# Attention scores from two row halves side by side, with ScalarE, TensorE, VectorE and GpSimd steps put in another order

## The chip, the cores and the metric

The kernel runs on one core of one Trainium2 chip. The core has five engines that run their own instruction streams and meet only at semaphores: TensorE (PE in the profile; its weight loads are shown apart as PEld), VectorE (DVE), ScalarE (ACT), GpSimd (POOL) and SyncE (SP). The metric is the device time of one execution in microseconds. Before the change it was 607.76 us, the median of three runs (606.57 to 608.26).

## The reference, cut to what matters

The reference is two layers of a gated network on x (16 x 128 x 256): a long convolution and a mixture of experts (layer 0), then a masked attention with compressed keys and a feed-forward part with weights rounded to three values (layer 1). The change touches the attention of layer 1 alone:

```python
kv_c = kv @ W_kvc
q_c = q @ W_dq
q_nope = (q_c @ W_uq).reshape(b, lq, H, HD).transpose(0, 2, 1, 3)
q_rope = (q_c @ W_qr).reshape(b, lq, H, R).transpose(0, 2, 1, 3)
k_nope = (kv_c @ W_uk).reshape(b, lk, H, HD)
v = (kv_c @ W_uv).reshape(b, lk, H, HD)
k_rope = kv_c @ W_kr
q_rope = _rope(q_rope, lq)
k_rope = _rope(k_rope, lk)
scores = (jnp.einsum('bhqd,bkhd->bhqk', q_nope, k_nope) + jnp.einsum('bhqr,bkr->bhqk', q_rope, k_rope)) * scale
good = (k_ids <= qs) & (k_ids >= qs - LOOKBACK)
scores = jnp.where(good[:, None, :, :], scores, NEG)
attn = jax.nn.softmax(scores, axis=-1)
out = jnp.einsum('bhqk,bkhd->bqhd', attn, v).reshape(b, lq, H * HD)
return out @ W_o
```

There are 16 batches, 16 heads, 128 queries and 128 keys. H is 16, HD 128, KVC 64, QC 96 and R 64. Everything is float32.

## The kernel before, in words

The kernel works in the compressed space: the products W_uq W_uk and W_uv W_o are made once, so that a head's query without rope has 64 entries, its rope part 64 more, and keys and values are the 64 entries of kv_c. The attention runs in 32 steps u. Step u handles the pair of heads m = u % 8 of the group of four batches g = u // 8. A score therefore is a product over 128 rows: 64 without rope and 64 with it.

Before, the query tile Q (line 150) holds for each head of the pair one block of 128 rows: head a = 0 has its entries without rope in rows 0 to 63 and its rope entries in rows 64 to 127, head a = 1 the other way round. The keys lie in two tiles to match, K01 (without rope above, rope below) and K10 (the other way round). One step runs like this:

- TensorE, `project(u)`: two matmuls make both heads' queries without rope in bank 2 (line 854) and their rope entries in bank 3 (line 856).
- ScalarE, `q_nope(u)`: copies bank 2 into Q, each head's 64 rows to their own place (lines 533, 534).
- VectorE, `rope(u)`: multiplies bank 3 with the sines and the cosines (line 1463) and exchanges rows by a shuffle (line 1467). GpSimd adds the two products into Q, one head's 64 rows after the other's (lines 1197, 1199).
- TensorE, `scores(u)`: for each head the mask is written into bank a by a bf16 matmul with the identity (line 867), and four matmuls (one per batch) over 128 rows add the scores (line 869).
- VectorE: the negated row maxima (line 1573). ScalarE: eight exponentials with their sums (line 581). VectorE: reciprocal and normalisation (lines 1586, 1587).
- TensorE, `transpose_probs(u)`: eight transposes into banks 5 and 6 (line 878). ScalarE copies them to PT (line 573).
- TensorE, `attend(u)`: eight products of 64 columns each, on alternating column halves, into bank 7 (line 889). ScalarE copies them to OT (line 590).
- TensorE, `out_piece(i)`: half of a batch's output, eight matmuls (line 898), once a whole group of eight steps is there. VectorE, `residual(i)`: adds it to X (line 1474) and takes its statistics.

Every engine walks the steps in its own written order, and that order and the semaphores set the schedule. TensorE: scores(u), transpose_probs(u-1), out_piece(u-9), project(u+2), attend(u-1), and in some steps the latent queries of the next group (`latent`) or rows and scales of the feed-forward part. ScalarE: probabilities' copy of u-1, exponentials of u, q_nope(u+2), output copy of u-1. VectorE: maxima of u, `combine` of an expert result (in steps with u % 8 < 4 and u < 24: two multiply-adds, lines 1447 and 1448, and statistics), residual(u-9), `row` (the layer normalisation of a batch, line 1227), normalisation of u, rope(u+2), and from step 25 on the rounding of the weights (`ternary`). GpSimd: reciprocal roots for the layer normalisation, the two sums of u, and the gather of expert rows (line 1172, an indirect DMA) that `combine` waits for; its sum of u waits for the gather of the step before.

The semaphores that matter here: q_n (query without rope copied), q_r (rope sums), s_ready (scores, once per head), max_ready, exp_done, p_norm (normalised), p_xp (transposed), pt_sb and ot_ready (ScalarE's copies), pv_ready (attention output), op_ready (output piece), res3 (residual).

## Time and profile before

| what | value |
|---|---|
| median of three runs | 607.76 us |
| profiled execution, its own time | 607.4 us |
| its span, first to last instruction | 605.6 us |
| mean granted TensorE clock | 0.976 of full |
| PE busy | 546.0 us, 90% of the span |
| PEld busy | 412.4 us, 68% |
| DVE busy | 446.9 us, 74% |
| ACT busy | 305.0 us, 50% |
| POOL busy | 267.3 us, 44% |

Busy times are sums over the whole span; the stages have different limits, so they are to be read with the windows below. Matmuls are pipelined and their ends are modelled: the distance between the starts of two groups of matmuls is what a group costs, not its length. A float32 matmul appears as two instructions, each with its own weight load. Step 0's scores begin at 254.97 us of the span, and the last attention output ends soon after 520 us; what comes before (layer 0) and after (the feed-forward part) isn't touched.

### The profile page before, as it was taken

To read this page: it belongs to the slowest core of one execution; us is meant where nothing else is said; L and a number is where in the kernel's file an instruction comes from. 1 tells how busy PE (TensorE), PEld (TensorE's weight loads), DVE (VectorE), ACT (ScalarE), POOL (GpSimd) and SP (SyncE) were. 2 spreads that over 40 slices of the span, in tenths; PEclk is the share of its full clock that TensorE was granted. 3 is DMA by queue.
4 is the path that set the end of the run, shared out by engine and by line. 5 is a ranking of instruction groups with operands and counts; after the bars stand their busy time and mean duration, and the time that the engine had idled before them with its cause. 6 is when DMAs were issued, how large, how long until landed. Compare 5 with 4: busy or idle time off the path is not lost.

```text
span 605.6 us, 10905 instructions
## 1 busy us (share of the span) xinstructions
PE 546.0 (90%) x3566; PEld 412.4 (68%) x3566; DVE 446.9 (74%) x1055; ACT 305.0 (50%) x908; POOL 267.3 (44%) x359
## 2 busy tenths in 40 slices
PE   0899899969999997777999899999999988899996
PEld 0677679547888864455666787878787767675554
DVE  4899997795764448789669976798668777557764
ACT  2711313503343334365887676776786756425552
POOL 3768882265555506377337731684333342000000
PEclk9999997979999999788999999999999999999999
DMA  7991101917777642011001100114000000000111
GB/s 231 354 312 54 36 18 45 248 43 217 202 212 208 139 126 71 0 36 35 2 2 37 36 1 1 37 33 142 1 1 2 1 1 2 2 1 11 34 36 61
DMA packets 40206, 45.85 MB, mean 76 GB/s; under 512 B 11470, under 2 KB 33304, under 8 KB 40152
## 3 DMA queue, kind: packets, MB, share of 16 engines
q1 hardware_dynamic: 29176, 28.11, 15.3%
q0 software_dynamic: 3792, 10.36, 7.2%
q10 hardware_dynamic: 7184, 6.69, 3.3%
q8 instruction: 30, 0.49, 0.3%
q14 instruction: 24, 0.20, 0.1%
HBM read 32.67 MB, written 12.48 MB: 75 GB/s over the span
## 4 chain that ended last, share of the span: by engine, by line
PE 63%; DVE 18%; ACT 8%; issue 6%; POOL 2%; DMA 2%; DVEq 0%; SPq 0%; ACTq 0%; POOLq 0%
PE PS L795 7%; PE PS L898 7%; PE PS L974 5%; PE PS L652 5%; PE PS L869 5%; ACT WE L581 4%; PE PS L811 3%; PE PS L889 3%; PE PS L878 3%; PE PS L988 3%; PE PS L856 2%; PE PS L671 2%; DVE WE L1463 2%; PE PS L854 2%; DVE AR L1377 2%
## 5 line engine op out<-in xcount | busy, mean ns | idle before, releaser
L1197 POOL TENSOR_TENSOR WE<-WE 64x512 f32<-64x512 f32 x32 | 43.3, 1352 | 121.4 <-issue 96.0
L581 ACT ACTIVATE WE<-PS,R 128x128 f32<-128x128 f32 x256 | 89.8, 382 | 12.2 <-DVE R L1573 12.2
L869 PEld LDWEIGHTS PS<-AR,WE 128*128 128x128 f32 x512 | 69.3, 196 | 3.5 <-issue 1.3
L869 PE MATMUL PS<-AR,WE 128*128 128x128 f32 x512 | 69.3, 280 | 0.0
L652 PE MATMUL PS<-AR 128*128 128x336 f32 (+1 forms) x192 | 51.4, 419 | 18.4 <-DMA AR<-Z 13.8
L573 ACT ACTIVATE WE<-PS 128x1024 f32<-128x1024 f32 x32 | 32.8, 1024 | 62.2 <-PE PS L878 59.3
L1161 POOL DMA_INDIRECT XN<-Xn,tok x47 | 44.7, 951 | 36.0 <-PE PS L780 30.4
L581 ACT ACTIVATION_READ_ACCUMULATOR WE<-PS,R 128x1 f32 x256 | 56.9, 222 | 0.0
L652 PEld LDWEIGHTS PS<-AR 128*128 128x128 f32 x192 | 36.2, 196 | 29.9 <-issue 20.5
L1112 POOL TENSOR_TENSOR AR<-CT 128x224 f32<-128x224 f32 (+6 forms) x105 | 46.8, 481 | 12.1 <-PE PS L652 12.1
L795 PE MATMUL PS<-WE,XN 128*128 x188 | 50.0, 388 | 1.4 <-ACT XN L506 0.9
L440 ACT ACTIVATE XN<-X,shift,rstd 128x256 f32<-128x256 f32 x31 | 17.2, 593 | 57.2 <-POOL shift L1100 57.2
L1172 POOL DMA_INDIRECT AR<-YG,slotB x32 | 34.2, 1069 | 24.9 <-DMA YG<-XN 15.7
L1199 POOL TENSOR_TENSOR WE<-WE 64x512 f32<-64x512 f32 x32 | 42.9, 1340 | 2.5
L1463 DVE TENSOR_TENSOR WE<-PS,cf 128x512 f32<-128x512 f32 x64 | 41.0, 681 | 4.0 <-PE PS L856 4.0
L889 PEld LDWEIGHTS PS<-WE,AR 128*64 128x64 f32 x512 | 27.3, 136 | 23.6 <-issue 15.9
L1573 DVE TENSOR_REDUCE R<-PS 128x4 f32<-128x512 f32 x64 | 41.0, 678 | 2.1 <-PE PS L869 1.8
L1088 POOL TENSOR_SCALAR rstd<-mv 128x1 f32<-128x1 f32 (+2 forms) x33 | 12.7, 384 | 63.3 <-DVE mv L1222 62.0
L1587 DVE TENSOR_TENSOR WE<-WE,R 128x1024 f32<-128x1024 f32 x32 | 39.5, 1233 | 1.1
L1427 DVE TENSOR_TENSOR XN<-XN,PS 128x128 f32<-128x128 f32 x47 | 13.5, 287 | 35.1 <-ACT XN L513 31.1
L974 PE MATMUL PS<-XN,AR 128*128 128x512 f16 x160 | 37.6, 379 | 1.0 <-DVE WE L1607 1.0
L1298 DVE TENSOR_TENSOR AR<-PS,QT 128x448 f32<-128x448 f32 (+6 forms) x112 | 38.3, 412 | 0.0
(205 smaller groups left out, 1232.9 us busy)
## 6 DMA issues: line engine op xcount, KB each, us to landing
YG<-XN ACTq DMA_DIRECT2D x47, 128.0 KB, 3.4
X<-in_x SPq DMA_DIRECT2D x4, 512.0 KB, 6.2
AR<-Z SPq DMA_DIRECT2D x4, 512.0 KB, 9.3
WE<-in_Wd SPq DMA_DIRECT2D x1, 2048.0 KB, 13.2
Xn<-XN SPq DMA_DIRECT2D x16, 128.0 KB, 1.7
AR<-in_Wo SPq DMA_DIRECT2D x1, 2048.0 KB, 9.9
...
```

Of the source, the lines that this page charges most:

```text
L581: ins = nc.scalar.activation(P[:, u % 2, i, :], bank(a)[:, b * 128:(b + 1) * 128], ACT.Exp, bias=nm[:, u % 2, i:i + 1], accum_out=rs[:, u ...
L652: ins = mm(dst, T[:, h, (lo - k) * 128:(lo - k + 1) * 128], kv[:, h % 2, k, n0:n0 + n], start=(k == 0), stop=(k == lo))
L795: ins = mm(bank(2 + m % 2)[:, 0:2 * I], xgT[:, m % 2, k, :], WGU[:, k, bass.ds(e, 1), :].rearrange("p e c -> p (e c)"), start=(k == 0), st ...
L869: ins = mm(bank(a)[:, b * 128:(b + 1) * 128], Q[:, u % 2, a, b * 128:(b + 1) * 128], keys[:, 4 * g + b, :], start=False, stop=(b == 3))
L889: ins = mm(bank(7)[64 * a:64 * a + 64, b * 128:(b + 1) * 128], KVr[:, 4 * g + b, :], PT[:, u % 2, 4 * a + b, :], start=True, stop=True)
L898: ins = mm(bank(b3)[:, 0:128], OT[g % 2][:, m, b, :], CW[:, m, half * 128:(half + 1) * 128], start=(m == 0), stop=(m == H // 2 - 1))
L974: ins = mm(bank(2 + 2 * (n % 2) + z)[0:m, :], w[:, k, c * 128:c * 128 + m], xp[g % 2][q][:, k, :], start=(k == 0 and q == 0), stop=(k == D ...
L1112: ins = tt(kv[:, h % 2, :, diag(d):diag(d) + n], CT[:, :, h, 0:n], CT[:, :, h, d * B:], ALU.mult)
L1161: pool.indirect_dma_start(out=xg[:, n % 4, :], out_offset=None, in_=Xn, in_offset=bass.IndirectOffsetOnAxis(ap=tok[:, n:n + 1], axis=0)).t ...
L1197: tt(Q[64:128, u % 2, 0, :], ra[64:128, u % 2, :], rbm[64:128, u % 2, :], ALU.add).then_inc(s.q_r, 1)
L1199: tt(Q[0:64, u % 2, 1, :], ra[0:64, u % 2, :], rbm[0:64, u % 2, :], ALU.add).then_inc(s.q_r, 1)
L1463: ins = tt(dst[:, u % 2, :].rearrange("p (b s) -> p b s", b=4), bank(3).rearrange("p (b s) -> p b s", b=4), w.unsqueeze(1).to_broadcast([1 ...
```

## The change

The query tile is split by kind: Qn holds both heads' entries without rope (head 0 in rows 0 to 63, head 1 in rows 64 to 127), Qr their rope entries. So ScalarE copies 128 rows at once and GpSimd adds 128 rows at once. The columns of W_qr are no longer exchanged between the two heads on their way in. In `scores` both masks come first, then eight products over 64 rows with Qn and eight with Qr; head 0 uses rows 0 to 63 for the part without rope and head 1 rows 64 to 127, and for either part the two heads alternate, each writing its own bank. Both s_ready signals come with the last two products, and VectorE's first maximum waits for both.

The orders change too. TensorE: scores(u), project(u+2), transpose_probs(u-1), out_piece(u-10), attend(u-2). ScalarE: exponentials of u, q_nope(u+2), probabilities' copy of u-1, output copy of u-2. VectorE: residual(u-10), and rope(u+2) ahead of the normalisation. GpSimd's sum of u waits for the scores of u-1 instead of those of u-2. The loops have one step more (34).

```diff
--- before.py
+++ after.py
@@ -147,7 +147,8 @@
         blkf = small2[:, 32:64].rearrange("p (v t) -> p v t", v=2)
         SP4 = R2[:, 1024:1536].rearrange("p (v n) -> p v n", v=4)
 
-        Q = WE[:, 0:2048].rearrange("p (u h n) -> p u h n", u=2, h=2)
+        Qn = WE[:, 0:1024].rearrange("p (u n) -> p u n", u=2)
+        Qr = WE[:, 1024:2048].rearrange("p (u n) -> p u n", u=2)
         P = WE[:, 2048:4096].rearrange("p (u i k) -> p u i k", u=2, i=8)
         PT = WE[:, 4096:6144].rearrange("p (u i k) -> p u i k", u=2, i=8)
         ra = WE[:, 6144:7168].rearrange("p (u n) -> p u n", u=2)
@@ -530,8 +531,7 @@
                 act.wait_ge(s.proj_n, u + 1)
                 if u >= 2:
                     act.wait_ge(s.s_ready, 2 * u - 2)
-                nc.scalar.activation(Q[0:64, u % 2, 0, :], bank(2)[0:64, :], ACT.Copy)
-                nc.scalar.activation(Q[64:128, u % 2, 1, :], bank(2)[64:128, :], ACT.Copy).then_inc(s.q_n, 1)
+                nc.scalar.activation(Qn[:, u % 2, :], bank(2), ACT.Copy).then_inc(s.q_n, 1)
 
 
             act.wait_ge(s.ab_w, 8 * 16)
@@ -564,13 +564,8 @@
                 latent(0, c)
             q_nope(0)
             q_nope(1)
-            for u in range(33):
+            for u in range(34):
                 g, m = u // 8, u % 8
-                if u >= 1:
-                    act.wait_ge(s.p_xp, u)
-                    if u >= 3:
-                        act.wait_ge(s.pv_ready, u - 2)
-                    nc.scalar.activation(PT[:, (u - 1) % 2], bank(5, 2).rearrange("p a (i q) -> p (a i) q", i=4), ACT.Copy).then_inc(s.pt_sb, 1)
                 if u < 32:
                     if u >= 2:
                         act.wait_ge(s.p_xp, u - 1)
@@ -583,11 +578,16 @@
                         ins.then_inc(s.exp_done, 1)
                 if u + 2 < 32:
                     q_nope(u + 2)
-                if u >= 1:
-                    act.wait_ge(s.pv_ready, u)
-                    if u - 1 >= 16:
-                        act.wait_ge(s.op_ready, 8 * ((u - 1) // 8 - 1))
-                    nc.scalar.activation(OT[(u - 1) // 8 % 2][:, (u - 1) % 8, :, :], bank(7).rearrange("p (b q) -> p b q", b=4),
+                if 1 <= u < 33:
+                    act.wait_ge(s.p_xp, u)
+                    if u >= 3:
+                        act.wait_ge(s.pv_ready, u - 2)
+                    nc.scalar.activation(PT[:, (u - 1) % 2], bank(5, 2).rearrange("p a (i q) -> p (a i) q", i=4), ACT.Copy).then_inc(s.pt_sb, 1)
+                if u >= 2:
+                    act.wait_ge(s.pv_ready, u - 1)
+                    if u - 2 >= 16:
+                        act.wait_ge(s.op_ready, 8 * ((u - 2) // 8 - 1))
+                    nc.scalar.activation(OT[(u - 2) // 8 % 2][:, (u - 2) % 8, :, :], bank(7).rearrange("p (b q) -> p b q", b=4),
                                          ACT.Copy).then_inc(s.ot_ready, 1)
                 if g < 3 and m in (2, 4, 5):
                     latent(g + 1, (2, 4, 5).index(m))
@@ -818,7 +818,7 @@
             def latent(g, c):
 
                 if g >= 2:
-                    pe.wait_ge(s.res3, 8 * (g - 1) + LATENT[c] - 8)
+                    pe.wait_ge(s.res3, 8 * (g - 1) + LATENT[c] - 9)
                 elif g == 1 and c == 0:
                     pe.wait_ge(s.qc_sb, 1)
                 if c < 2:
@@ -859,16 +859,21 @@
 
             def scores(u):
                 g = u // 8
-                pe.wait_ge(s.q_n, u + 1)
-                for a, keys in enumerate((K01, K10)):
-                    pe.wait_ge(s.q_r, 2 * u + a + 1)
+                for a in range(2):
                     if u >= 1:
                         pe.wait_ge(s.exp_done, 2 * u - 1 + a)
                     mm(bank(a), identb, maskb[:, 4 * g:4 * g + 4, :].rearrange("p b k -> p (b k)"), start=True, stop=False)
+                pe.wait_ge(s.q_n, u + 1)
+                for part, q in enumerate((Qn, Qr)):
+                    if part == 1:
+                        pe.wait_ge(s.q_r, u + 1)
                     for b in range(4):
-                        ins = mm(bank(a)[:, b * 128:(b + 1) * 128], Q[:, u % 2, a, b * 128:(b + 1) * 128], keys[:, 4 * g + b, :],
-                                 start=False, stop=(b == 3))
-                    ins.then_inc(s.s_ready, 1)
+                        for a in range(2):
+                            lo = 64 * a
+                            ins = mm(bank(a)[:, b * 128:(b + 1) * 128], q[lo:lo + 64, u % 2, b * 128:(b + 1) * 128],
+                                     (K01, K10)[a ^ part][lo:lo + 64, 4 * g + b, :], start=False, stop=(part == 1 and b == 3))
+                            if part == 1 and b == 3:
+                                ins.then_inc(s.s_ready, 1)
 
             def transpose_probs(u):
                 pe.wait_ge(s.p_norm, u + 1)
@@ -999,15 +1004,17 @@
             pe.wait_ge(s.mask, 4)
             pe.wait_ge(s.kr_sb, 1)
             pe.wait_ge(s.kr_mul, 2)
-            for u in range(33):
+            for u in range(34):
                 g, m = u // 8, u % 8
                 if u == 16:
                     pe.wait_ge(s.kr_sb, 2)
                 if u < 32:
                     scores(u)
+                if u + 2 < 32:
+                    project(u + 2)
                 if 1 <= u < 32:
                     transpose_probs(u - 1)
-                if u >= 9:
+                if u >= 10:
                     v = u - 1
                     if v // 8 < 3 and v % 8 in LATENT[0:2]:
                         pe.wait_ge(s.xn3_T, 2 * (v // 8 + 1) + LATENT.index(v % 8) + 1)
@@ -1017,25 +1024,23 @@
                         pe.wait_ge(s.scale_sb, 1)
                     elif v in FFN_ROWS:
                         pe.wait_ge(s.split_lo, FFN_ROWS.index(v) + 1)
-                    elif v >= 9:
-                        pe.wait_ge(s.res3, u - 9)
-                    out_piece(u - 9, 4)
+                    elif v >= 10:
+                        pe.wait_ge(s.res3, u - 10)
+                    out_piece(u - 10, 4)
                 if u == 32:
                     pe.wait_ge(s.ternary, 3)
                     up(0)
                     transpose_probs(31)
-                if u + 2 < 32:
-                    project(u + 2)
-                if u >= 1:
-                    attend(u - 1)
+                if u >= 2:
+                    attend(u - 2)
                 if g < 3 and m in LATENT:
                     latent(g + 1, LATENT.index(m))
                 if u in FFN_ROWS:
-                    pe.wait_ge(s.res3, u - 8)
+                    pe.wait_ge(s.res3, u - 9)
                     rows(0, FFN_ROWS.index(u))
                 if u == FFN_SCALE:
                     pe.wait_ge(s.abs_sum, 3)
-                    pe.wait_ge(s.res3, u - 8)
+                    pe.wait_ge(s.res3, u - 9)
                     mm(bank(4)[:, 0:3], onesf[:, :], small[:, 32:35], start=True, stop=True).then_inc(s.scale_r, 1)
 
 
@@ -1193,11 +1198,9 @@
                     b = 4 * ((u - 1) // 8 + 1) + (u - 1) % 8
                     pool.wait_ge(gat[b % 4], 32 * (b // 4 + 1))
                 if u >= 2:
-                    pool.wait_ge(s.s_ready, 2 * u - 2)
-                tt(Q[64:128, u % 2, 0, :], ra[64:128, u % 2, :], rbm[64:128, u % 2, :], ALU.add).then_inc(s.q_r, 1)
-                pool.wait_ge(s.q_r, 2 * u + 1)
-                tt(Q[0:64, u % 2, 1, :], ra[0:64, u % 2, :], rbm[0:64, u % 2, :], ALU.add).then_inc(s.q_r, 1)
-                pool.wait_ge(s.q_r, 2 * u + 2)
+                    pool.wait_ge(s.s_ready, 2 * u)
+                tt(Qr[:, u % 2, :], ra[:, u % 2, :], rbm[:, u % 2, :], ALU.add).then_inc(s.q_r, 1)
+                pool.wait_ge(s.q_r, u + 1)
                 if 0 <= v + 2 < 24 and (v + 2) % 8 < 4:
                     gather(4 * ((v + 2) // 8 + 1) + (v + 2) % 8)
             rsqrt(8, 4, s.d_stats, 3, s.rstd4)
@@ -1458,7 +1461,7 @@
             def rope(u):
                 dve.wait_ge(s.proj, u + 1)
                 if u >= 2:
-                    dve.wait_ge(s.q_r, 2 * u - 2)
+                    dve.wait_ge(s.q_r, u - 1)
                 for dst, w in ((rbm, sinT), (ra, cosT)):
                     ins = tt(dst[:, u % 2, :].rearrange("p (b s) -> p b s", b=4), bank(3).rearrange("p (b s) -> p b s", b=4),
                              w.unsqueeze(1).to_broadcast([128, 4, 128]), ALU.mult)
@@ -1565,28 +1568,28 @@
             keys_add(1, 1)
             rope(0)
             rope(1)
-            for u in range(33):
+            for u in range(34):
                 if u < 32:
                     for a in range(2):
                         h = slice(4 * a, 4 * a + 4)
-                        dve.wait_ge(s.s_ready, 2 * u + a + 1)
+                        dve.wait_ge(s.s_ready, 2 * u + 2)
                         red(nm[:, u % 2, h], bank(a).rearrange("p (i k) -> p i k", i=4), AX, ALU.max, negate=True).then_inc(s.max_ready, 1)
                 if u < 24 and u % 8 < 4:
                     combine(4 * (u // 8 + 1) + u % 8)
                 if u == FFN_SCALE + 1:
                     scales()
-                if u >= 9:
-                    residual(u - 9, 4)
+                if u >= 10:
+                    residual(u - 10, 4)
                 if 0 <= u - 1 < 24 and (u - 1) % 8 < 4:
                     row(4 * ((u - 1) // 8 + 1) + (u - 1) % 8)
                 if u == FFN_ROWS[0] - 1:
                     rows(0)
+                if u + 2 < 32:
+                    rope(u + 2)
                 if u < 32:
                     dve.wait_ge(s.exp_done, 2 * u + 2)
                     link(nc.vector.reciprocal(ri[:, u % 2, :], rs[:, u % 2, :]))
                     tt(P[:, u % 2], P[:, u % 2], ri[:, u % 2, :].unsqueeze(2).to_broadcast([128, 8, 128]), ALU.mult).then_inc(s.p_norm, 1)
-                if u + 2 < 32:
-                    rope(u + 2)
                 if u == 19:
                     nc.vector.memset(w2f[:, NC - 1, :], 0.0).then_inc(s.w_abs, 1)
                 if u in FFN_ROWS:
@@ -1683,7 +1686,7 @@
         "x": tiles(x), "ctxd": np.ascontiguousarray(back(tiles(ctx_2048), 2).reshape(128, NT, DK, 128).transpose(3, 2, 1, 0)), "segT": t(itok_BxS_0_1023), "gates": np.concatenate([np.asarray(g_xattn), np.asarray(g_ffn)]),
         "ssm": L0_xattn_ssm_kernel, "ssmD": L0_xattn_D, "WrT": t(L0_ffn_Wr), "rbias": L0_ffn_bias,
         "Wg": L0_ffn_Wg, "Wu": L0_ffn_Wu, "Wd": L0_ffn_Wd, "sWg": L0_ffn_sWg, "sWu": L0_ffn_sWu, "sWd": L0_ffn_sWd,
-        "Wkvc": back(L1_xattn_W_kvc, 0), "Wdq": L1_xattn_W_dq, "WuqT": t(L1_xattn_W_uq), "Wqr": np.asarray(L1_xattn_W_qr).reshape(QC, H // 2, 2, R)[:, :, ::-1, :][..., _rotation_order()],
+        "Wkvc": back(L1_xattn_W_kvc, 0), "Wdq": L1_xattn_W_dq, "WuqT": t(L1_xattn_W_uq), "Wqr": np.asarray(L1_xattn_W_qr).reshape(QC, H // 2, 2, R)[..., _rotation_order()],
         "WukT": t(L1_xattn_W_uk), "Wkr": np.asarray(L1_xattn_W_kr)[:, _rotation_order()], "WuvT": t(L1_xattn_W_uv), "Wo": L1_xattn_W_o,
         "w1T": t(L1_ffn_w1), "w3T": t(L1_ffn_w3), "w2T": t(L1_ffn_w2), "constf": cf,
     }
```

## Rows read from the trace of the kernel before

**Rows 1.** Windows: bounds and length, each engine's busy us, clock, DMA share, GB/s.

```profile
254.97:342.64 87.67, 76.28 (x531) 56.15 (x530) 72.01 (x126) 62.64 (x223) 53.22 (x52) 0.96 0.08 24
342.64:448.61 105.97, 105.44 (x828) 83.93 (x825) 81.19 (x157) 75.75 (x269) 49.38 (x48) 1.00 0.10 32
448.61:507.24 58.63, 54.68 (x443) 44.48 (x442) 47.50 (x89) 39.25 (x137) 23.11 (x16) 1.00 0.01 1
```

**Rows 2.** Timeline of step 17, PE: start, length, line, operation, count, [idle before, releaser].

```profile
391.24 0.39 PE L867 MATMUL PS<-AR,cb 128*128 128x512 bf16 x1
...
393.46 1.04 PE L878 MATMUL PS<-cf,WE 128*128 128x128 f32 x8
...
394.33 1.95 PE L898 MATMUL PS<-CW,QT 128*128 128x128 f32 x16
...
396.12 1.02 PE L854 MATMUL PS<-XN,WN 96*128 96x512 f32 x2
...
396.98 1.02 PE L856 MATMUL PS<-XN,WE 96*128 96x512 f32 x2
...
397.93 1.09 PE L889 MATMUL PS<-WE,AR 128*64 128x128 f32 x16
...
398.96 0.39 PE L867 MATMUL PS<-AR,cb 128*128 128x512 bf16 x1
```

**Rows 3.** Timelines of DVE and ACT from the normalisation of step 6 on.

```profile
310.51 0.20 DVE L1586 RECIPROCAL R<-R 128x8 f32<-128x8 f32 x1 [2.60 <-ACT WE L581]
...
311.88 1.28 DVE L1463 TENSOR_TENSOR WE<-PS,cf 128x512 f32<-128x512 f32 x2
...
313.83 1.27 DVE L1573 TENSOR_REDUCE R<-PS 128x4 f32<-128x512 f32 x2
...
317.53 0.20 DVE L1586 RECIPROCAL R<-R 128x8 f32<-128x8 f32 x1 [2.43 <-ACT WE L581]
...
314.60 0.37 ACT L581 ACTIVATE WE<-PS,R 128x128 f32<-128x128 f32 x1 [0.42 <-DVE R L1573]
```

**Rows 4.** Timeline of POOL: the first sum of steps 1 and 4.

```profile
260.37 1.49 POOL L1197 TENSOR_TENSOR WE<-WE 64x512 f32<-64x512 f32 x1 [1.90 <-DMA AR<-YG,slotB]
...
284.22 1.27 POOL L1197 TENSOR_TENSOR WE<-WE 64x512 f32<-64x512 f32 x1 [1.11 <-DMA AR<-YG,slotB]
```

**Rows 5.** Groups by line and form: count, busy us, mean ns, idle before.

```profile
L533 ACT ACTIVATE WE<-PS 64x512 f32<-64x512 f32 x32 | 19.2, 601 | 3.4 <-PE PS L858 2.1 <-PE PS L854 1.2
L1199 POOL TENSOR_TENSOR WE<-WE 64x512 f32<-64x512 f32 x32 | 42.9, 1340 | 2.5
L1129 POOL TENSOR_TENSOR AR<-AR 128x512 f32<-128x512 f32 x4 | 5.0, 1263 | 7.1 <-ACT AR L473 7.0
L1448 DVE SCALAR_TENSOR_TENSOR X<-AR,wcB,X 128x256 f32<-128x256 f32 x16 | 18.4, 1150 | 0.6
L1311 DVE SCALAR_TENSOR_TENSOR X<-PS,tg,X 128x256 f32<-128x256 f32 x16 | 7.5, 472 | 1.5 <-PE PS L671 1.5
```

**Rows 6.** Timeline of PE's weight loads ahead of the attention steps.

```profile
230.25 0.20 PEld L907 LDWEIGHTS PS<-AR,Wkrs 64*64 64x64 f32 x4
...
232.12 1.43 PEld L930 LDWEIGHTS PS<-AR 128*96 128x96 f32 x16 [0.81 <-issue]
```

**Rows 7.** Timeline of PE: the first mask of steps 4 and 9.

```profile
288.07 0.39 PE L867 MATMUL PS<-AR,cb 128*128 128x512 bf16 x1
...
323.26 0.38 PE L867 MATMUL PS<-AR,cb 128*128 128x512 bf16 x1 [0.38 <-ACT WE L581]
```

**Rows 8.** Timeline of PE: waits from step 24 on.

```profile
460.54 2.05 PE L898 MATMUL PS<-CW,CT 128*128 128x128 f32 x16 [0.71 <-DVE small L1483]
...
486.48 2.05 PE L898 MATMUL PS<-CW,CT 128*128 128x128 f32 x16 [1.44 <-DVE XN L1539]
...
507.24 0.38 PE L867 MATMUL PS<-AR,cb 128*128 128x512 bf16 x1 [1.38 <-POOL WE L1199]
...
519.64 1.09 PE L889 MATMUL PS<-WE,AR 128*64 128x128 f32 x16 [1.11 <-ACT WE L573]
```

## The prediction

> **What bounds the kernel now.** The page comes first: TensorE (PE) is busy 90% of the span, but an average over stages decides nothing, so I cut the span at the stage that the diff touches, the 32 attention steps u (a pair of heads, four batches each). The windows show three stretches of it. Steps 0 to 10 (87.67 us) leave PE 11.4 us idle; steps 11 to 23 (105.97 us) leave it 0.5 us; steps 24 to 30 (58.63 us) leave it 4 us [rows 1]. Then the timeline of PE in a full step: scores from 391.24 to 393.46 (2.22 us), transposes 0.87, output piece 1.79, two projections 0.86 and 0.95, attention output 1.03, and the next step begins at 398.96, 7.72 us on, without a gap [rows 2]. So steps 11 to 30 go at PE's pace: an edit there is worth what it changes in PE's own work, plus the stalls that are left. Without an output piece (before step 9) PE's step is 7.72 - 1.79 = 5.93 us.
>
> The early steps are slower than that. The chain of waits names DVE and ACT there, and the two engines' timelines show a ring: reciprocal and normalisation from 310.51 to 311.88 (1.37), rope with its shuffle to 313.83 (1.95), row maximum to 314.60, where the first exponential starts (0.77), eight exponentials until the next reciprocal at 317.53 (2.93) [rows 3]. That is 7.02 us, 1.1 above PE's 5.93. Steps 0 to 3 have a second ring, over POOL: the first of its two sums starts at 260.37 in step 1 and at 284.22 in step 4, 7.95 us a round, in which two sums, two gather issues and the gather's landing follow each other [rows 4].
>
> **The change part by part.** I lay each stretch out anew from these durations.
>
> *Queries in halves.* ScalarE copies 128x512 once and not 64x512 twice: 0.60 us less a step [rows 5]. POOL adds 128x512 once. The old kernel has that shape elsewhere: 1.263 us, against 1.340 for the second of the two halves, which goes; so 1.34 us less a step, or 1.42 with the difference [rows 5]. Neither engine bounds the late steps, so there it is worth nothing. At the start, q_nope(0) stands ahead of the second projection: 0.6 us.
>
> *The scores.* Eight matmuls over 128 rows become sixteen over 64 rows, in pairs of row halves. No row of before has two row halves at work. Bounds: if a pair runs side by side, the sixteen take what the eight take, +0; if one after the other, they take twice. The nearest row is the attention output: sixteen instructions on alternating column halves (eight products, each in two instructions) in 1.03 us, where eight full fp32 products over the same 128 columns take 1.79 (the output piece) [rows 2]. So halves of the array do run in pairs. The weights could still be the limit: sixteen loads of 96 columns, one array region after itself, take 1.43 us, (1.43 - 0.165) / 15 = 0.084 us each, which is 0.112 for 128 columns; 32 such loads one after another would be 3.6 us against the 1.78 of today. But four loads for two column halves took 0.20 us together, 0.02 us apart [rows 6]: loads into different halves overlap. I take +0, and keep +1.8 us a step for the rival.
>
> *Going into the halves and out.* The projection whose successor is the attention output takes 0.95 us and the one before it 0.86, so going in costs 0.09; the sixteen instructions at half of 0.107 (0.87 / 8, the transposes) are 0.86, and the next mask starts 1.03 after their start, so going out costs 0.17 [rows 2]. The change adds one such way in and out a step: +0.26 us, bounds 0 and 0.6 (twice this and a little).
>
> *Steps 0 to 3.* One sum of about 1.34 us leaves each of three rounds of POOL's ring: 4.0 us. DVE follows closely: maxima 1.27, combine 1.9, row 0.4, rope 1.95, normalisation 1.4 make 6.9 us, so a round can't fall far below 6.9. From step 0's masks to step 4's (254.97 to 288.07, 33.1 us) I get 29.3: 3.8 less. Combine is 1.9 by this: two multiply-adds and 0.6 of statistics. The second multiply-add is held while POOL adds and takes 1150 ns on average; the same size from PSUM, in a stage without POOL's sums, takes 472 [rows 5]. With the sum moved to the maxima, which read PSUM, I take a value between: bounds 1.5 (twice 0.47) and 2.6 (as now).
>
> *Steps 4 to 8.* With rope ahead of the normalisation and exponentials ahead of the probabilities' copy, the ring is normalisation 1.4, maximum 0.77, exponentials 2.93: 5.1 us; rope (1.95) fits beside the exponentials. What is late next: scores follow all eight exponentials (a row half writes either bank), so masks and scores 2.0, maximum 0.77, exponentials 2.93 with two handovers: 5.9; and PE: 5.93 + 0.26 = 6.2. PE decides. Five steps at 6.2 and 2.3 us of latent work are 33.3, against 288.07 to 323.26, 35.19 [rows 7]: 1.9 less.
>
> *Steps 9 and 10.* DVE bound them (masks at 323.26 and, two steps on, 342.64: 19.4 us) [rows 1, 7]. Now DVE needs 6.9 and 7.3 (a residual), and PE adds 0.5 of latent transposes: 14.9 with the handovers: 4.5 less, of which one output piece (1.79) only moves: it comes back at the end.
>
> *Steps 11 to 30.* +0.26 in 20 steps: +5.2. Stalls on PE that go: 0.71 us at 460.54, where an output piece waited for DVE's scales, 1.44 at 486.48 (split rows) and 1.38 at 507.24 (POOL's second sum) [rows 8]: what PE wanted now comes earlier, or PE asks later: -3.5. The new wait: the residual stands on DVE ahead of rope and normalisation, and its output piece now comes after the projections, 1.72 + 0.87 + 1.79 = 4.4 us after the scores. Queued behind it: rope 1.95 and normalisation 1.4, done at about 8.3 to 8.9, and the next scores end at 8.0; PE wants the probabilities 1.72 us after those. Spare: 0.8 us; in steps with combine and row (16 to 20) next to nothing. I take 0, and 0.5 to 0.9 a step for a rival. POOL's sum now waits for the scores of the step before; behind it on POOL are the gather of the step and the next reciprocal root. The sum ends 1.4 us after those scores and is wanted 3.6 us or more after them; the gather (2.4 us of issue and about 1.9 to land) is there 6 us after them, just when the next combine wants it. The probabilities' copy goes behind the exponentials and the query copy; its reader, the attention output, is a step later, so nobody waits. The projection moved ahead waits for the copy and the rope of the step before, both done by then.
>
> *The end.* Step 33 is new: it holds the last attention output and one output piece (+1.79, the one moved), and these fill the 1.11 us in which PE waited for the copy at 519.64 [rows 8]: about +0.9 net.
>
> Sum: -0.6 - 3.8 - 1.9 - 4.5 + 5.2 - 3.5 + 0.9 = -8.2 us. The profiled execution took 607.4 (span 605.6 and 1.8 around it), the median of the three runs is 607.76, 0.06% above. 607.4 - 8.2 = 599.2; I forecast 599.
>
> **The rivals.**
>
> *The halves run one after another (slower).* Place: the sixteen products. Price 1.8 us a step [rows 6]. For it: a load's time in the trace follows its columns, and a half row load has all 128 of them. Against it: the overlapping loads of column halves. Full steps: 20 x 1.8 = 36. Early steps: PE's step becomes 6.2 + 1.8 = 8.0, above the 7.0 of today, which takes back nearly all of the 10.8 won there and 1 more. 599 + 36 + 12 = 647. It decides from about 0.4 us a step on, where the 8 us are used up. The Trainium skill's TensorE: Matmul & The Clock Gate, LDWEIGHTS, has a load's time go by its columns and not by its rows, which speaks for this rival, and the Trainium skill's TensorEngine Tiling (Array Packing), Tiling Modes, has different tiles load and multiply in parallel, which speaks against it: 647 by the one, 599 by the other. No row here loads two row halves.
>
> *The gain is eaten (no change).* Either the way in and out costs 0.6 (20 x 0.34 = 6.8 more), or DVE's spare 0.8 us is gone: normalisation late by 0.5 to 0.9 in the eleven steps with combine, row or ternary work (16 to 20, 25 to 30), 6 to 10 us. For it: DVE busy 81.19 of 105.97 us, and a residual that waits longer [rows 1]. Against it: the ternary work stands behind the normalisation. 605 to 609.
>
> *More than forecast.* Combine at 1.5 us in eight steps and stalls gone altogether: 5 us more, 594.
>
> **How the numbers follow.** Forecast 0.62, its own range 594 to 604. Halves in turn 0.17. Eaten 0.14. More 0.07. A measurement of this kernel tells 0.3%, 1.8 us, from no change: 606 to 609.6 is the same. The range 591 to 614 takes in the forecast, the better case and the eaten one, and leaves out the first rival and some tails, about 0.2. Faster: 0.62 + 0.07 + 0.03 of the eaten case = 0.72; same 0.08; slower 0.17 + 0.03 = 0.20.
>
> **What would show it.** Scores of a full step at 2.2 to 2.5 us in PE's timeline, and not 4: halves side by side. First masks of two neighbouring full steps 7.9 to 8.1 apart. Steps 4 to 8 at 6.2 apart with no reciprocal-to-rope row ahead of the maximum. Multiply-adds in combine at 0.35 to 0.6 us. PE without waits for POOL in steps 1 and 31. Wrong if the scores take more than 2.7 us, if PE waits for normalised probabilities in steps 16 to 20, or if the first masks of steps 0 and 11 stand more than 82 us apart (I expect 77).

## The result and the profile after

The changed kernel takes 605.5 us (median, 602.2 to 608.7), the kernel before 608.0 in the same comparison: ratio 0.9956 [0.9938, 0.9974], 2.5 us or 0.4% faster. Forecast were 599 and 8 to 9 us. The spread goes with TensorE's granted clock: of the twenty executions of the changed kernel the six at a mean clock of 0.977 took 606.5 to 608.7 us, the nine at 0.983 took 602.2 to 605.4. The profiled execution took 605.4 us, its span 603.6.

The page's first lines of the kernel after: span, then busy time, share and instructions of an engine.

```profile
span 603.6 us, 11802 instructions
...
PE 553.3 (92%) x4078; PEld 409.8 (68%) x4078; DVE 434.9 (72%) x1055; ACT 283.9 (47%) x876; POOL 224.0 (37%) x327
```

DVE, ACT and POOL lost 12, 21 and 43 us of work, and PE gained 7. The windows of the kernel after, cut at the masks of steps 0, 11, 24 and 31 and at the last output pieces, are the answer to [rows 1] (columns as there):

```profile
254.54:332.01 77.47, 73.97 (x675) 52.09 (x674) 63.09 (x123) 53.47 (x210) 35.97 (x42) 0.98 0.10 29
332.01:442.61 110.60, 110.60 (x1037) 84.34 (x1034) 75.68 (x157) 68.71 (x257) 32.87 (x33) 1.00 0.10 30
442.61:502.50 59.89, 57.15 (x554) 44.35 (x553) 48.87 (x89) 33.42 (x128) 13.28 (x9) 1.00 0.00 1
502.50:519.41 16.91, 15.21 (x154) 12.66 (x154) 8.47 (x17) 9.29 (x32) 0.41 (x2) 1.00 0.01 1
```

Against before the four stretches changed by -10.20 (87.67), +4.63 (105.97), +1.26 (58.63) and +2.72 us (14.19, from the mask at 507.24 to the piece at 521.43). With 0.43 us at the start that is -2.0, the change of the span. So 10.6 us were won up to step 11, and 8.6 given back. The second window shows how: PE is busy in all 110.60 us, so what step 11 to 23 lose is PE's own work.

The first stretch holds one more difference. TensorE's granted clock fell to the lower of its two levels (1.2 of 2.4 GHz) twice before, in step 1 and at the start of step 3 (windows of the kernel before):

```profile
263.00:266.00 3.00, 3.00 (x15) 2.71 (x14) 2.96 (x5) 0.00 (x0) 2.42 (x3) 0.50 0.05 11
280.00:283.00 3.00, 2.90 (x13) 2.78 (x14) 2.92 (x6) 0.65 (x2) 2.69 (x3) 0.50 0.21 55
```

In the kernel after it fell once, in step 2:

```profile
269.00:272.00 3.00, 3.00 (x28) 3.00 (x30) 2.50 (x5) 0.94 (x2) 0.93 (x3) 0.50 0.17 53
```

Before, PE had waited 2.89 us (to 261.96) and 3.37 us (to 280.10) ahead of the two falls; after, 1.04 and 1.01 us at the masks of step 2, whose products then took 3.57 us where they take 1.98 at the full clock. How much of the 10.2 us comes from the fall that went is not shown: no run holds the clock fixed.

PE's timeline of step 15 after, the answer to [rows 2]:

```profile
366.76 0.60 PE L865 MATMUL PS<-AR,cb 128*128 128x512 bf16 x2
367.29 2.06 PE L873 MATMUL PS<-AR,WE 64*128 64x128 f32 x32
369.28 1.12 PE L854 MATMUL PS<-XN,WN 96*128 96x512 f32 x2
370.24 1.02 PE L856 MATMUL PS<-XN,WE 96*128 96x512 f32 x2
371.10 1.04 PE L883 MATMUL PS<-cf,WE 128*128 128x128 f32 x8
371.97 1.95 PE L903 MATMUL PS<-CW,CT 128*128 128x128 f32 x16
373.85 1.09 PE L894 MATMUL PS<-WE,AR 128*64 128x128 f32 x16
374.88 0.60 PE L865 MATMUL PS<-AR,cb 128*128 128x512 bf16 x2
```

A full step takes 8.12 us where it took 7.72: masks and products 2.52 (before 2.22), and the projection behind them 0.96, where the first one took 0.86. So the price of the row halves is 0.30 in the scores and 0.10 behind them.

In steps 25 to 31 other waits stand where those of [rows 8] stood (PE's timeline after, waits from step 26 on):

```profile
463.88 1.09 PE L883 MATMUL PS<-cf,WE 128*128 128x128 f32 x8 [0.30 <-DVE WE L1592]
...
469.46 0.39 PE L865 MATMUL PS<-AR,cb 128*128 128x512 bf16 x1 [0.87 <-ACT WE L576]
...
498.23 1.09 PE L883 MATMUL PS<-cf,WE 128*128 128x128 f32 x8 [0.87 <-DVE WE L1592]
...
502.50 0.39 PE L865 MATMUL PS<-AR,cb 128*128 128x512 bf16 x1 [0.36 <-ACT WE L576]
...
503.90 0.39 PE L865 MATMUL PS<-AR,cb 128*128 128x512 bf16 x1 [1.01 <-ACT WE L576]
```

PE now waits for normalised probabilities (L1592) or for exponentials that must have read the bank (L576). With one more of 0.28 these are 3.7 us.

### The profile page after: what moved, and what is told of

Its sections match the earlier page's. It is cut to its first block, busy times and chain, and to the rows that moved or that the text cites. A ratio compares the mean times of both kernels' runs of the same rounds, so it can differ in the third digit from the quotient of the medians.

```text
span 603.6 us, 11802 instructions
## 1 busy us (share of the span) xinstructions
PE 553.3 (92%) x4078; PEld 409.8 (68%) x4078; DVE 434.9 (72%) x1055; ACT 283.9 (47%) x876; POOL 224.0 (37%) x327
## 4 chain that ended last, share of the span: by engine, by line
PE 74%; DVE 13%; ACT 5%; DMA 4%; issue 4%; POOL 1%; DVEq 0%; ACTq 0%; POOLq 0%
PE PS L873 9%; PE PS L903 8%; PE PS L795 7%; PE PS L652 6%; PE PS L979 5%; PE PS L894 5%; PE PS L854 4%; PE PS L883 4%; PE PS L856 4%; PE PS L811 3%; PE PS L993 3%; PE PS L671 2%; PE PS L865 2%; ACT WE L576 2%; DVE AR L1380 2%
## 5 line engine op out<-in xcount | busy, mean ns | idle before, releaser
L576 ACT ACTIVATE WE<-PS,R 128x128 f32<-128x128 f32 x256 | 89.9, 377 | 87.1 <-DVE R L1576 87.1
L1202 POOL TENSOR_TENSOR WE<-WE 128x512 f32<-128x512 f32 x32 | 46.7, 1458 | 152.6 <-PE PS L873 139.2
L873 PEld LDWEIGHTS PS<-AR,WE 64*128 64x128 f32 x1024 | 61.2, 192 | 12.1 <-issue 9.4
L652 PE MATMUL PS<-AR 128*128 128x336 f32 (+1 forms) x192 | 52.7, 427 | 18.3 <-DMA AR<-Z 13.7
L873 PE MATMUL PS<-AR,WE 64*128 64x128 f32 x1024 | 67.4, 283 | 0.0
L576 ACT ACTIVATION_READ_ACCUMULATOR WE<-PS,R 128x1 f32 x256 | 55.4, 216 | 0.0
L1477 DVE SCALAR_TENSOR_TENSOR X<-PS,tg,X 128x128 f32<-128x128 f32 x32 | 11.1, 349 | 46.9 <-PE PS L903 46.9
L1177 POOL DMA_INDIRECT AR<-YG,slotB x32 | 32.0, 999 | 26.2 <-DMA YG<-XN 17.0
L883 PEld LDWEIGHTS PS<-cf,WE 128*128 128x128 f32 x256 | 29.7, 141 | 17.5 <-issue 13.5
L1592 DVE TENSOR_TENSOR WE<-WE,R 128x1024 f32<-128x1024 f32 x32 | 39.2, 1225 | 1.1
L1093 POOL TENSOR_SCALAR rstd<-mv 128x1 f32<-128x1 f32 (+2 forms) x33 | 10.9, 329 | 74.2 <-DVE mv L1225 73.2
L795 PEld LDWEIGHTS PS<-WE,XN 128*128 128x128 f32 x188 | 31.9, 190 | 6.5 <-issue 3.4
```

The lines of the kernel that those rows point to most:

```text
L576: ins = nc.scalar.activation(P[:, u % 2, i, :], bank(a)[:, b * 128:(b + 1) * 128], ACT.Exp, bias=nm[:, u % 2, i:i + 1], accum_out=rs[:, u ...
L652: ins = mm(dst, T[:, h, (lo - k) * 128:(lo - k + 1) * 128], kv[:, h % 2, k, n0:n0 + n], start=(k == 0), stop=(k == lo))
L795: ins = mm(bank(2 + m % 2)[:, 0:2 * I], xgT[:, m % 2, k, :], WGU[:, k, bass.ds(e, 1), :].rearrange("p e c -> p (e c)"), start=(k == 0), st ...
L873: ins = mm(bank(a)[:, b * 128:(b + 1) * 128], q[lo:lo + 64, u % 2, b * 128:(b + 1) * 128], (K01, K10)[a ^ part][lo:lo + 64, 4 * g + b, :], ...
L883: ins = tr(bank(5 + i // 4)[:, (i % 4) * 128:(i % 4 + 1) * 128], P[:, u % 2, i, :], ident)
L1202: tt(Qr[:, u % 2, :], ra[:, u % 2, :], rbm[:, u % 2, :], ALU.add).then_inc(s.q_r, 1)
```

## The experiments

The table shows the profiled execution of each timed kernel by stretch, in us: between the first masks of steps 0, 11 and 31 and to the first of the last group's output pieces. Where the trace lacks a first mask its place comes from what follows it, so a bound can be off by 0.3. Below, each ratio is to the kernel before, from executions of the same comparison, with its 95% interval; of each edit the main lines are shown.

| kernel | 0 to 11 | 11 to 31 | 31 to the end | sum | full step |
|---|---|---|---|---|---|
| before | 87.67 | 164.60 | 14.19 | 266.5 | 7.72 |
| after | 77.47 | 170.49 | 16.91 | 264.9 | 8.12 |
| whole rows, new orders | 82.50 | 164.92 | 15.73 | 263.2 | 7.72 |
| halves, old orders | 83.78 | 170.51 | 13.69 | 268.0 | 8.08 |
| after, residual late | 77.52 | 167.58 | 19.65 | 264.8 | 8.12 |
| the same, early at the end | 77.53 | 167.57 | 15.51 | 260.6 | 8.12 |
| after, attention output beside the scores | 77.40 | 177.46 | | | 8.02 |
| after, sum early | 77.46 | 171.50 | 15.52 | 264.5 | 8.12 |
| halves to step 11, then whole | 76.00 | 164.98 | 16.01 | 257.0 | 7.72 |
| the same, residual late | 77.48 | 163.20 | 16.02 | 256.7 | 7.72 |
| halves to step 9, residual late | 77.33 | 162.82 | 15.72 | 255.9 | 7.72 |

Differences of 1.5 us in the first column can be the clock's. The two rows with halves to step 11 (76.00 and 77.48) have the same code in steps 0 to 9; they differ in steps 0 to 3 alone (27.10 and 28.58 us), and the clock fell in step 1 of the one and in step 2 of the other.

### The two parts of the change, each alone

The new orders with whole rows, two copies and two sums:

```diff
-    act.activation(Qn[:, u % 2, :], bank(2), Copy)
+    act.activation(Q[0:64, u % 2, 0, :], bank(2)[0:64, :], Copy)
+    act.activation(Q[64:128, u % 2, 1, :], bank(2)[64:128, :], Copy)
```

> The changed orders kept, the queries put back into whole blocks of 128 rows (two copies, two sums, the old scores). Theory A: going into row halves and out again costs TensorE 0.40 us a step (8.12 against 7.72 from mask to mask in the trace after), 8 us in the twenty full steps, and the orders alone win the early steps. Then full steps are 7.72 again, steps 4 to 8 stay near 6.0 to 6.3, POOL's ring in steps 0 to 3 gives back 0 to 4 us for its second sum, and the time is 597.5 to 601.5. Theory B: the early gain comes from the halves (one copy and one sum less a step) and not from the orders. Then steps 4 to 8 are near 7.0 again and the time is 605 or more.

Measured: 604.3 us (601.6 to 606.4), ratio 0.9923 [0.9894, 0.9951].

The row halves with the orders of before:

```diff
-    tt(Q[64:128, u % 2, 0, :], ra[64:128], rbm[64:128], add)
-    tt(Q[0:64, u % 2, 1, :], ra[0:64], rbm[0:64], add)
+    tt(Qr[:, u % 2, :], ra, rbm, add)
```

> The row halves kept (one copy, one sum, sixteen products in pairs), all orders and the attention output as before the change, GpSimd's sum not tied to the scores of the step before. Theory A: full steps 8.1 us, steps 4 to 8 still 7.0 or a little more, since normalisation, rope and maximum follow each other as before; steps 0 to 3 up to 4 us shorter by POOL's single sum: 608 + 8 - 4 = 612, between 609 and 616. Theory B: early steps as short as in the changed kernel, 600 to 605.

Measured: 609.7 us (607.1 to 612.3), ratio 1.0022 [1.0001, 1.0043].

The table takes the two apart. Up to step 11 the orders win 5.2 us and the halves 3.9; together they win 10.2. From step 11 to 31 the halves cost 5.9 and the orders next to nothing (+0.3). At the end the orders cost 1.5. So the halves alone win nothing, and the orders alone are as good as the whole change, though 3 us slower than the upper end of theory A. What holds the orders back early is, by the traces, POOL's second sum. These are waits on PE's timeline of the run with whole rows (steps 1 and 10, and a latent stage behind step 10):

```profile
264.27 0.38 PE L867 MATMUL PS<-AR,cb 128*128 128x512 bf16 x1 [2.91 <-POOL WE L1197]
...
329.12 0.38 PE L867 MATMUL PS<-AR,cb 128*128 128x512 bf16 x1 [0.97 <-POOL WE L1197]
...
339.30 0.63 PE L832 MATMUL PS<-cf,XN 128*128 128x128 f32 x4 [1.46 <-DVE X L1474]
```

L1197 is the first sum of a step. It starts when the gather of the step before has landed, and that gather is issued behind the second sum: from the first sum of step 0 to that of step 1 POOL takes 7.15 us here and 5.86 in the kernel after. The residual that the latent stage waits for stands on DVE behind a combine whose two multiply-adds, beside the two sums, take 1.55 and 1.38 us (0.48 each in the kernel after).

### Do two row halves run side by side?

```diff
-    for b in range(4):
-        for a in range(2):
+    for a in range(2):
+        for b in range(4):
```

> The changed kernel, the same sixteen products over 64 rows, but all four of one head ahead of the four of the other, so that neighbours in the order use the same row half. If the two halves run side by side only when neighbours alternate, the scores take about 3.6 us and not 1.98, full steps 9.7 and not 8.12, early steps near 8.0: 640 to 648. If neighbours need not alternate, or if pairs never ran side by side: 605.

Measured: 627.7 us in one execution, between the two cases expected. Full steps stand 8.88 apart. The products of one step, and the projection behind them, when a head's four products follow each other:

```profile
388.77 2.82 PE L873 MATMUL PS<-AR,WE 64*128 64x128 f32 x32
391.52 1.12 PE L854 MATMUL PS<-XN,WN 96*128 96x512 f32 x2
```

From 1.99 they grew to 2.75 us. So the alternation does pair the two halves, and the rival with halves in turn falls. What is lost without it is 0.76 us a step, less than half of what the rival had put on it.

### What the 0.40 us of a full step are

Both projections of step u+2 between the products without rope and those with it, so that PE goes into the halves and out twice a step:

```diff
     for part, q in enumerate((Qn, Qr)):
         if part == 1:
+            project(u + 2)
             pe.wait_ge(s.q_r, u + 1)
```

> The changed kernel with both projections of step u+2 placed between the eight score products without rope and the eight with rope, so that TensorE goes twice a step into the row halves and out of them. No instruction is added. Theory A: 0.40 us a step is the price of one way in and out: full steps at 8.5 us, 20 of them and about 6 early steps that TensorE bounds, 613 to 617 us. Rival B: the 0.40 belong to the sixteen products themselves (32 weight loads of half the rows that don't quite pair up) and not to the way: full steps at 8.1 to 8.2, 604 to 607 us.

Measured: 633.7 us in one execution, more than either theory gave: up to step 11 it lost 22 us (99.8 against 77.5), in steps that PE doesn't fill. There PE's waits for exponentials sum to 12.8 us, against 3.5 in the kernel after: the scores now end behind both projections, and the next masks wait for the exponentials that follow the scores. The granted clock of that stretch was lower too, 0.91 against 0.98. From step 11 to 31 it lost 5.3. There PE's timeline of a full step answers the question:

```profile
391.22 0.60 PE L865 MATMUL PS<-AR,cb 128*128 128x512 bf16 x2
391.76 1.16 PE L875 MATMUL PS<-AR,WE 64*128 64x128 f32 x16
392.85 1.12 PE L854 MATMUL PS<-XN,WN 96*128 96x512 f32 x2
393.81 1.02 PE L856 MATMUL PS<-XN,WE 96*128 96x512 f32 x2
394.76 1.16 PE L875 MATMUL PS<-AR,WE 64*128 64x128 f32 x16
395.86 1.09 PE L885 MATMUL PS<-cf,WE 128*128 128x128 f32 x8
...
399.69 0.61 PE L865 MATMUL PS<-AR,cb 128*128 128x512 bf16 x2
```

The step takes 8.47, 0.35 more: two times 1.09 or 1.10 for the products instead of once 1.99 (0.20), 0.09 more for the second projection, which now stands ahead of a change, and 0.05 more for the transposes, now behind one. Every change of shape costs on both of its sides.

The products without rope a second time, with no change of shape added:

```diff
-    for part, q in enumerate((Qn, Qr)):
+    for part, q in ((0, Qn), (0, Qn), (1, Qr)):
```

> The changed kernel with the eight products without rope written twice (so the scores are not the reference's): sixteen instructions more a step in the same row halves, no way in or out added. Theory A: eight half products are four pairs in two instructions each, 8 x 0.107 = 0.86 us when they run side by side, and the 0.40 us that a full step grew stand at the way in and out: full steps at 8.95 to 9.02. Rival B: the 0.40 us are spread over the sixteen pairs of instructions, 0.025 each: eight pairs then cost 1.06 and full steps stand at 9.15 to 9.22. About 29 steps are lengthened in either case: 625 to 634 us.

Measured: 629.0 us in one execution, full steps 9.02 apart. One step's products and the projection behind them:

```profile
388.24 2.95 PE L873 MATMUL PS<-AR,WE 64*128 64x128 f32 x48
391.12 1.12 PE L854 MATMUL PS<-XN,WN 96*128 96x512 f32 x2
```

Sixteen more instructions cost 0.90 us a step, 0.056 each, the upper edge of theory A. All 32 of a step are 1.80 at that rate, what eight whole products took (1.78). So the products cost nothing extra, and the 0.40 are the way in and out, all but a few hundredths. The Trainium skill's TensorEngine Tiling (Array Packing), Key Properties, says that changing the tiling mode, and not just the tile, drains TensorE; the extra way in and out with its 0.35 us agrees.

The attention output (column halves) right behind the scores (row halves), to save one return to the whole array:

```diff
     scores(u)
+    attend(u - 2)
     project(u + 2)
 ...
-    attend(u - 2)
```

> The changed kernel with the attention output of step u-2 moved on TensorE from the end of the step to right behind the scores, ahead of the projections. All work and all waits stay; TensorE goes from row halves straight into column halves and back to the whole array once, not twice a step. Theory A: each change of the array's shape costs TensorE time (0.40 us a full step for the row halves, 0.26 for the column halves), so one return less saves 0.15 to 0.25 us a step: full steps at 7.87 to 7.97 instead of 8.12, 20 of them, 600 to 603 us. Rival B: the price stands at the way into the row halves and in the products alone, and a direct change from rows to columns costs what the two ways cost: full steps stay at 8.08 to 8.15 and the time at 604 to 607 us.

Measured: 613.5 us (609.5 to 615.0), ratio 1.0117 [1.006, 1.0173]: about 1.2% slower, outside either theory. The full step did fall, to 8.02, so a direct change from rows to columns saves 0.10, less than theory A had. But now the output piece ends the step, 1 us later, and with it comes the residual that stands ahead of rope and normalisation on DVE. A residual on DVE's timeline of the kernel after, in the step whose masks stand at 366.76:

```profile
373.96 0.35 DVE L1477 SCALAR_TENSOR_TENSOR X<-PS,tg,X 128x128 f32<-128x128 f32 x1 [3.25 <-PE PS L903]
```

And with the attention output moved, in the step whose masks stand at 400.31:

```profile
408.53 0.35 DVE L1479 SCALAR_TENSOR_TENSOR X<-PS,tg,X 128x128 f32<-128x128 f32 x1 [2.69 <-PE PS L903]
```

It starts 8.2 us behind the masks and not 7.2, past the end of its step. Who waits next are the stages that want the residual, as a latent stage on PE's timeline of the same run does, and the masks, which wait 5.4 us for exponentials in all:

```profile
399.85 0.63 PE L832 MATMUL PS<-cf,XN 128*128 128x128 f32 x4 [0.81 <-DVE X L1479]
```

Steps 11 to 31 took 7 us more. An edit that looked like a saving of PE's work alone moved the wait that the forecast had put at a spare of 0.8 us.

### The stalls of steps 25 to 31

The residual behind rope and normalisation wherever no other stage needs it early:

```diff
-    if u >= 10:
+    if u >= 10 and early:
         residual(u - 10, 4)
     ...
     tt(P, P, ri, mult)
+    if u >= 10 and not early:
+        residual(u - 10, 4)
```

> The changed kernel, with VectorE's residual behind the normalisation, except in the steps whose latent, row or scale work on TensorE waits for it (10, 12, 13, 18, 20, 21, 24, 26, 27). Theory C: the residual's wait for its output piece, which now comes after the projections, makes VectorE late in the steps with weight rounding, and TensorE's waits from step 25 on (0.30, 0.87, 0.28, 0.87, 0.36 and 1.01 us) are its price. Then most of these 3.7 us go and the time is 602 to 603.5. Rival: the rounding itself makes VectorE late, whatever the residual does: within 1 us of the changed kernel, 605.

Measured: 605.8 us (602.4 to 607.6), ratio 0.9945 [0.9917, 0.9974], not to be told from the changed kernel's 0.9956. Steps 11 to 31 became 2.9 us shorter, and the end 2.7 longer. PE's timeline there:

```profile
506.95 1.09 PE L894 MATMUL PS<-WE,AR 128*64 128x128 f32 x16
510.70 3.47 PE L903 MATMUL PS<-CW,CT 128*128 128x128 f32 x16 [2.66 <-DVE X L1477]
```

The output piece behind step 31 needs the bank that step 31's residual must have read, and that residual now waited for step 31's exponentials. So the same with steps 30 and up early:

```diff
-    early = ... or u == FFN_SCALE
+    early = ... or u == FFN_SCALE or u >= 30
```

> The changed kernel (row halves in all steps) with VectorE's residual behind rope and normalisation, except where it is needed early and in steps 30 to 33. Theory A: in the earlier run with the late residual the stalls of steps 25 to 31 went (2.7 us) and came back as one wait of 2.66 us of an output piece for the residual of step 31; with that residual early again, the 2.7 us stay won: 602 to 603.5 us. Rival B: the end is set by the exponentials of step 31 and the wait only moves on: 605 to 606 us.

Measured: 602.6 us (599.3 to 603.3), ratio 0.9907 [0.987, 0.9945]. The 2.66 us are gone, and by the table 4.3 us are won on the changed kernel from step 0 to the end. The whole profiled execution is 2.7 us shorter, since its step 0 began 1.5 us later (256.03 against 254.54), in a part that the edit doesn't touch. Of the 3.7 us of waits from step 26 on, 1.0 stays. So the residual ahead of the normalisation was the cause of most of the late stalls; the rounding of the weights is the same in this run and does not make them alone.

### POOL's sum at the maxima

```diff
-    pool.wait_ge(s.s_ready, 2 * u)
+    pool.wait_ge(s.s_ready, 2 * u - 2)
```

> The changed kernel with POOL's sum of step u waiting for the scores of u-2 as before the change, not for those of u-1. Theory A: the sum then runs beside VectorE's multiply-adds in combine again, the second of which goes from 0.48 us in the late steps back to 1.1 or 1.2; that is late where VectorE paces (steps 0 to 3, 8, 9) and in the steps that have a combine and a residual: 606.5 to 609 us. Rival B: the earlier sum frees the next gathers earlier, and TensorE paces anyway: 603 to 606 us.

Measured: 605.2 us (601.9 to 607.9), ratio 0.9961 [0.9936, 0.9985], not to be told from the changed kernel's 0.9956. Theory A falls, and so does its reason. With the early sum the second multiply-add stays at 0.48 us. What grows is the sum. POOL's timeline of step 15 in the run with the early sum:

```profile
368.06 2.32 POOL L1202 TENSOR_TENSOR WE<-WE 128x512 f32<-128x512 f32 x1 [6.92 <-DVE WE L1470]
```

DVE's timeline of the same run and step:

```profile
368.04 1.23 DVE L1592 TENSOR_TENSOR WE<-WE,R 128x1024 f32<-128x1024 f32 x1
```

POOL's timeline of the kernel after, same step:

```profile
369.56 1.26 POOL L1202 TENSOR_TENSOR WE<-WE 128x512 f32<-128x512 f32 x1 [6.86 <-PE PS L873]
```

Beside the normalisation, which started 0.02 us earlier, the sum takes 2.32 instead of 1.26, nearly the 1.23 of the normalisation more. The Trainium skill's SBUF — State Buffer, Who interferes with whom, calls the port pair that VectorE and GpSimd share an exclusive lock; these rows agree. PE doesn't notice, since it wants the sum much later.

So the new wait did not free the multiply-adds. What did is the second sum that went. The second multiply-add in the view of one line, kernel before (ns: least, median, most; first and last start):

```profile
L1448 DVE SCALAR_TENSOR_TENSOR X<-AR,wcB,X x16: 484/1371/1377, 234.0 to 412.2; 128x256 f32<-128x256 f32 x16
```

And after:

```profile
L1451 DVE SCALAR_TENSOR_TENSOR X<-AR,wcB,X x16: 484/485/1369, 234.9 to 404.1; 128x256 f32<-128x256 f32 x16
```

With the new orders, the new wait among them, but two sums (whole rows):

```profile
L1448 DVE SCALAR_TENSOR_TENSOR X<-AR,wcB,X x16: 485/1370/1382, 236.4 to 409.2; 128x256 f32<-128x256 f32 x16
```

And with the old orders and the old wait, but one sum (halves, old orders):

```profile
L1451 DVE SCALAR_TENSOR_TENSOR X<-AR,wcB,X x16: 483/485/1370, 235.7 to 411.1; 128x256 f32<-128x256 f32 x16
```

Neither the orders nor the wait free it while there are two sums, and once there is one it is free without them, but for the first two steps.

### Row halves only where they pay

Halves in steps 0 to 11, whole rows from step 12 on. The rope weights get a third block of 64 columns, so that a step can take its two heads in either order:

```diff
+    HALVES = 12
 ...
+    a0 = 0 if u < HALVES else 1
-    mm(bank(3), WRA[:, m, :, :], qc)
+    mm(bank(3), WRA[:, m, a0:a0 + 2, :], qc)
 ...
+    scores_halves(u) if u < HALVES else scores_whole(u)
```

> The changed orders with row halves in steps 0 to 11 and whole rows (two copies, two sums, eight products over 128 rows, a maximum per head) from step 12 on; the rope weights have a third block of 64 columns so that a step can take its heads in either order. Theory A: the row halves are worth their price where POOL, DVE and ACT set the pace (steps 0 to 10) and cost 0.40 us a step where TensorE does: masks of steps 0 and 11 stand 77 to 78 us apart as in the changed kernel, full steps from 12 on 7.72 apart, 20 x 0.40 = 8 us less, of which the stalls of steps 24 to 31 may eat up to 3: 597 to 601 us. Rival B: POOL's second sum and ACT's second copy come back as waits in the steps from 12 on as the whole-row run had them early (3 us at a time): 602 to 606 us.

Measured: 598.3 us (595.6 to 601.9), ratio 0.9884 [0.9847, 0.9922]. PE's timeline of a full step is that of before again, 7.73 from mask to mask:

```profile
369.68 0.39 PE L897 MATMUL PS<-AR,cb 128*128 128x512 bf16 x1
...
377.41 0.39 PE L897 MATMUL PS<-AR,cb 128*128 128x512 bf16 x1
```

With the residual late as well:

> The kernel with halves in steps 0 to 11 and whole rows after, and VectorE's residual behind rope and normalisation in the steps where nobody needs it early (not in steps 30 and 31, so that the last output pieces find their bank free). Theory A: TensorE's waits for normalised probabilities in steps 25 to 31 come from the residual standing ahead of them (about 3 us); with them gone it is 2 to 3 us faster than the run with halves and whole rows alone: 594 to 598 us. Rival B: with a full step of 7.72 DVE's chain of maximum, combine, rope and normalisation is itself as long as the step and its order changes nothing: within 1 us of the run without it.

Measured: 597.2 us (596.3 to 600.4), ratio 0.9864 [0.9827, 0.9901]. The two times can't be told apart; by the table the stretch from 11 to 31 is 1.8 us shorter. Its windows (columns as in [rows 1]):

```profile
254.27:331.75 77.48, 73.97 (x676) 52.02 (x675) 63.14 (x123) 53.91 (x211) 35.96 (x42) 0.98 0.10 29
331.75:437.86 106.11, 105.85 (x845) 85.30 (x843) 84.55 (x161) 77.38 (x270) 48.05 (x46) 1.00 0.10 31
437.86:494.95 57.09, 54.69 (x442) 45.05 (x441) 46.34 (x85) 37.60 (x135) 21.41 (x16) 1.00 0.01 1
```

The first row is that of the changed kernel, the second that of the kernel before. The second multiply-add of combine takes 0.48 us there in steps 1 to 3 and 8 to 10, and 1.37 to 1.56 again in steps 11 and 16 to 19, where POOL adds twice. And with the halves in steps 0 to 9 only:

> Row halves in steps 0 to 9 only, whole rows from step 10 on, residual late but early in steps 30 and 31. Theory A: steps 10 and 11 are TensorE's already, so each saves 0.40 us more than with halves to step 11: 596 to 598 us, steps 10 and 11 at 8.2 and 7.72. Rival B: POOL's second sum comes back as a wait at steps 10 and 11, as the whole-row run had it in its steps 9 and 10 (0.97 and 0.24 us and a latent stage of 11.75): 598.5 to 601 us.

Measured: 596.1 us (595.0 to 597.4), ratio 0.9829 [0.9805, 0.9854]. No wait for POOL came back. From step 9 to 12 its trace shows 22.5 us against 23.1 with halves to step 11; 0.8 were expected. Whether it beats that kernel was not measured side by side. Both beat the two kernels compared here.

## Why the prediction missed

Right in sign and in the first half, wrong in size: 2.5 us where 8 to 9 were forecast. By its own steps, from the profiled executions:

- The start, -0.6: measured -0.4. The wait of the second projection for ScalarE's copy fell from 1.28 to 0.69 us as forecast, but step 0 began at 252.4 to 256.8 us among the kernels with one copy, so the place of the start tells little.
- Steps 0 to 3, -3.8: 33.10 became 28.58, -4.5. That one sum less shortens POOL's ring is borne out: the halves alone bring these steps to about 30 us, the orders alone to 32.5. The reason given for the multiply-adds was wrong: they came free through the sum that went and not through POOL's wait, and combine fell to its lower bound (two of 0.48 and 0.6 of statistics) and not to 1.9. One of the two falls of the clock went as well, at an unknown price.
- Steps 4 to 8, -1.9: 35.19 became 33.94, -1.25. PE did decide, but at 6.33 a step, not 6.2: 5.93 and a way in and out of 0.40, not 0.26.
- Steps 9 and 10, -4.5: 19.38 became 14.95, -4.4. From step 0's masks to step 11's the forecast was 77 us, and 77.5 were measured. That they agree so well is luck: the misses of 0.7 in steps 0 to 3 and of 0.65 in steps 4 to 8 cancel.
- **Steps 11 to 30, the way in and out, +5.2: this step failed in size.** It took 0.26 us a step from the column halves of the attention output, and the row halves cost 0.40: 20 x 0.40 = 8.0, 2.8 more; by the windows PE's busy time from step 11 to 31 grew by 7.6. The bounds of 0 to 0.6 held it; masks 8.12 apart and scores of 2.52 us lie just past the 8.1 and 2.5 that the forecast had set as its sign.
- **The late stalls, -3.5: this step failed.** The three waits of [rows 8] did go, but 2.7 us of others stand between step 25 and the mask of step 31, and 1.0 behind it; by the windows PE's idle time from step 11 to 31 fell from 4.5 us to 2.7, by 1.7 and not 3.5. The forecast named the place (the residual ahead of rope and normalisation) and then took 0 for it. It looked for the shortage in steps 16 to 20, which have combine and row; it came in steps 26 to 31, which have the rounding of the weights. That work stands behind the normalisation, which the forecast counted against the rival, but ahead of the next maxima. DVE's timeline after: the residual of step 29, then the rounding ahead of the maxima of step 30, whose scores end at about 497.3 (masks 494.77 and 2.52):

```profile
493.86 0.35 DVE L1477 SCALAR_TENSOR_TENSOR X<-PS,tg,X 128x128 f32<-128x128 f32 x1 [1.82 <-PE PS L903]
...
498.10 2.03 DVE L1504 TENSOR_SCALAR AR<-AR,small 128x1536 f32<-128x1536 f32 x1
500.16 1.29 DVE L1576 TENSOR_REDUCE R<-PS 128x4 f32<-128x512 f32 x2
```

  The maxima come 2.9 us late, the exponentials with them, and step 31's masks wait for those.
- **The end, +0.9: measured +2.7.** The output piece was counted as moved. The attention output, now two steps behind, is moved as well: 1.03 us more of PE's work after the last masks. And step 31's second mask waits 1.01 us for exponentials.

These misses (+0.2 up to step 11; +4.2 from there to step 31, 2.4 of it PE's work and 1.8 its idle time; +1.8 at the end) make the 6.2 us by which the span missed. The rival of an eaten gain, 605 to 609 us, had the time and a part of each of its two reasons.

What stays open: why halves in turn lose only 0.76 us, and where the 1.1 us come from by which the two parts together (10.2 up to step 11) win more than each alone (5.2 + 3.9). Neither was tried. The 1.1 us are less than the 1.5 by which the place of a fall of the clock moved that stretch: the clock fell twice in it before and with whole rows, once after, and not at all with the halves and the old orders.
